# Value products from folded weights: one plain product against three rounded passes

## The edit

`wvo` becomes `wvo_hl`, two fp32r matrices: the high part is ScalarE's copy of the folded weights, the rest is VectorE's difference between them and that high part. Each of the four value products becomes three passes: high by high, low input by high weights, high input by low weights. For group 0 VectorE's copy (cN0) becomes ScalarE's copy (hN0) and VectorE's subtraction (lN0); for group 1 ScalarE's copy stays as hN1, and VectorE has a subtraction (lN1) more, after n10q. Step V11 moves behind T10q, and its copy cV11 behind c10q. The step lists follow.

```diff
-        wvo = sb("wvo", [P, H * D])
+        wvo_hl = sb("wvo_hl", [P, 2, H * D], fp32r)
...
             def values_in(t, g):
-                return pe.matmul(V_B[t][g][:, :], xT[:, t * P:(t + 1) * P], wvo[:, g * GW:(g + 1) * GW], start=True, stop=True)
+                for n, (a, b) in enumerate(((0, 0), (1, 0), (0, 1))):
+                    mm = pe.matmul(V_B[t][g][:, :], xT_hl[:, a, t * P:(t + 1) * P], wvo_hl[:, b, g * GW:(g + 1) * GW],
+                                   start=(n == 0), stop=(n == 2))
+                return mm
...
-            pe.wait_ge(dve_step, dve_at["cN0"])
+            pe.wait_ge(dve_step, dve_at["lN0"])
             done("p11k", project_split(1, 1, "k"))
...
             done("T01q", turn(0, 1, "q"))
-            pe.wait_ge(act_step, act_at["cN1"])
-            done("V11", values_in(1, 1))
             pe.wait_ge(dve_step, dve_at["n10q"])
             pe.wait_ge(act_step, act_at["c00k"])
             done("T10q", turn(1, 0, "q"))
+            pe.wait_ge(dve_step, dve_at["lN1"])
+            done("V11", values_in(1, 1))
             pe.wait_ge(act_step, act_at["c01q"])
             done("ends0", ends(0))
...
             done("ln00", act.activation(lms[:, 0, 0, :], ssq[:, 0, 0, :], ACT.Ln, bias=ev[:, 0:1]))
+            act.wait_ge(pe_step, pe_at["N0"])
+            done("hN0", act.activation(wvo_hl[:, 0, 0 * GW:1 * GW], N_B[0][:, :], ACT.Copy))
             done("decaye", act.activation(decay_e[:, :, :].rearrange("p h k -> p k h"),
...
             act.wait_ge(pe_step, pe_at["N1"])
-            done("cN1", act.activation(wvo[:, 1 * GW:2 * GW], N_B[1][:, :], ACT.Copy))
+            done("hN1", act.activation(wvo_hl[:, 0, 1 * GW:2 * GW], N_B[1][:, :], ACT.Copy))
...
+            act.wait_ge(pe_step, pe_at["T10q"])
+            done("c10q", turned(1, 0, "q"))
             act.wait_ge(pe_step, pe_at["V11"])
             done("cV11", values(1, 1))
-            act.wait_ge(pe_step, pe_at["T10q"])
-            done("c10q", turned(1, 0, "q"))
...
-            dve.wait_ge(pe_step, pe_at["N0"])
-            done("cN0", dve.tensor_copy(wvo[:, 0 * GW:1 * GW], N_B[0][:, :]))
+            dve.wait_ge(act_step, act_at["hN0"])
+            done("lN0", dve.tensor_tensor(wvo_hl[:, 1, 0 * GW:1 * GW], N_B[0][:, :],
+                                          wvo_hl[:, 0, 0 * GW:1 * GW].bitcast(fp32), ALU.subtract))
...
             done("n10q", scaled_heads(1, 0, "q"))
+            dve.wait_ge(act_step, act_at["hN1"])
+            done("lN1", dve.tensor_tensor(wvo_hl[:, 1, 1 * GW:2 * GW], N_B[1][:, :],
+                                          wvo_hl[:, 0, 1 * GW:2 * GW].bitcast(fp32), ALU.subtract))
             dve.wait_ge(dve_step, dve_at["rn11"])
             done("n11k", scaled_heads(1, 1, "k"))
```

## The computation

```python
xn = _layernorm(x)
# attention: 8 heads of 128, chunks of C = 64
q = _rms_norm(heads(xn @ Wq.T)) * qk_gain
k = _rms_norm(heads(xn @ Wk.T))
v = heads(xn @ Wv.T)
g = sigmoid(xn @ Wg.T + bg)
attn = softmax(where(mask, q @ k.T / sqrt(DK), -inf))     # inside a chunk
y = attn @ v + q @ state                                   # state: decayed sum of k.T @ v
y = y @ Wo.T
# experts: softmax over 8 experts, each takes its best 64 tokens
h = gelu(xin @ w1) @ w2
out = scatter_add(gate * h).astype(bfloat16)
return x + y + out
```

## The kernel as it stood

| what | value |
|---|---|
| time, median of 3 runs | 55.7 us |
| profiled execution, span of the slowest core | 53.2 us |
| cores in that execution | 52.1 to 53.2 us |
| TensorE busy | 44.7 us (84%) |
| VectorE busy | 34.9 us (66%) |
| ScalarE busy | 32.6 us (61%) |
| chain that ended last, by engine | PE 77%, ACT 8%, DMA 6%, DVE 2%, issue 2% |
| granted TensorE clock, die 0 and die 1 | 1.000 and 1.000 |

### Profiler output for the unedited kernel

The page is one execution under the profiler, slowest core; times in us unless marked ns, Lnnn a source line. Parts: engine busy times, 40 slices in busy tenths (PEclk is TensorE's granted clock), DMA queues, the critical chain, the costliest instruction groups (busy, mean ns, idle before and its releaser), DMA issues.

```text
span 53.2 us, 1112 instructions; the slowest of 8 cores (52.1 to 53.2 us)
## 1 busy us (share of the span) xinstructions
PE 44.7 (84%) x386; PEld 33.8 (64%) x388; DVE 34.9 (66%) x110; ACT 32.6 (61%) x111; POOL 11.3 (21%) x40
## 2 busy tenths in 40 slices
PE   0004699999999999989994999999999999999920
PEld 0002587725987695789923999785326489989910
DVE  0016868543899999998989999669775207340630
ACT  4500529756997999896999385997255760460200
POOL 4604878878874000000000000000000000000000
PEclk9999999999999999999999999999999999999999
DMA  0567999900001799999899999950000000000011
GB/s 0 126 91 200 320 271 274 373 31 0 0 6 49 145 139 188 403 320 305 259 348 265 302 320 366 360 206 3 0 0 0 0 0 0 12 0 0 0 44 55
DMA packets 3189, 7.69 MB, mean 145 GB/s; under 512 B 360, under 2 KB 1008, under 8 KB 3184
## 3 DMA queue, kind: packets, MB, share of 16 engines
q1 hardware_dynamic: 3184, 7.62, 48.5%
HBM read 7.48 MB, written 0.14 MB: 143 GB/s over the span
## 4 chain that ended last, share of the span: by engine, by line
PE 77%; ACT 8%; DMA 6%; DVE 2%; issue 2%
PE bank L398 11%; PE bank L429 7%; PE bank L441 7%; PE bank L342 7%; DMA xs_in<-xs 6%; PE bank L347 5%; PE bank L358 5%; PE bank L338 5%; PE bank L372 4%; PE bank L435 4%; ACT ex L620 4%; PE bank L363 4%; PE bank L352 3%; PE bank L381 2%; PE bank L392 2%; ACT kT L599 2%
## 5 line engine op out<-in xcount | busy, mean ns | idle before, releaser
L769 DVE SCALAR_TENSOR_TENSOR ahead<-probs_row,probs,tie 128x256 bf16<-128x256 f32 x16 | 6.7, 478 | 0.0
L398 PE MATMUL bank<-vS,AT 128*128 128x128 f32 x48 | 6.2, 279 | 0.0
L398 PEld LDWEIGHTS bank<-vS,AT 128*128 128x128 f32 x48 | 5.7, 192 | 0.1
L748 DVE TENSOR_TENSOR qk<-bank,rn 128x512 f32<-128x512 f32 x8 | 5.0, 682 | 0.0
L744 DVE TENSOR_REDUCE ssq<-sq 128x4 f32<-128x512 f32 x5 | 3.3, 682 | 2.3 <-ACT sq L589 2.3
L620 ACT ACTIVATE ex<-bank,neg_max 128x64 f32<-128x64 f32 x16 | 4.3, 369 | 0.4 <-DVE neg_max L774 0.4
L454 PE MATMUL bank<-ident,xc 128*128 128x128 f32 x1 | 0.5, 472 | 4.7 <-DVE xc L809 4.7
L358 PE MATMUL bank<-ident,qk 128*128 128x128 f32 x32 | 4.4, 274 | 0.0
L358 PEld LDWEIGHTS bank<-ident,qk 128*128 128x128 f32 x32 | 3.7, 141 | 0.8 <-DVE qk L748 0.5
L429 PE MATMUL bank<-w_in,picked 128*64 128x512 f32 x16 | 4.1, 611 | 0.0
L363 PE MATMUL bank<-wvo,xT 128*128 128x512 f32 x8 | 4.0, 606 | 0.0
(11 more groups left out here) (173 smaller groups left out, 98.3 us busy)
## 6 DMA issues: line engine op xcount, KB each, us to landing
w_in<-w SPq DMA_DIRECT2D x8, 512.0 KB, 12.3
probs_row<-probs_dram SPq DMA_DIRECT2D x2, 512.0 KB, 6.8
wqk_in<-wk_T SPq DMA_DIRECT2D x2, 256.0 KB, 4.9
wv_in<-wv SPq DMA_DIRECT2D x2, 256.0 KB, 6.6
wo_in<-wo_T SPq DMA_DIRECT2D x2, 256.0 KB, 6.6
wqk_in<-wq_T SPq DMA_DIRECT2D x2, 128.0 KB, 3.6
wqk_in<-wq_T SPq DMA_DIRECT2D x1, 256.0 KB, 5.0
xs_in<-xs SPq DMA_DIRECT2D x1, 140.5 KB, 3.0
```

The source lines that it names most:

```text
L398: mm = pe.matmul(OB[dst], AT[:, g, h, blk, :], vS[:, src, g * G + h, :], start=(first and h == 0), stop=(last and h == G - 1))
L748: return dve.tensor_tensor(qk[:, g, t, w, :].rearrange("p (h d) -> p h d", h=G), PJ[g][t][name][:, :].rearrange("p (h d) -> p h d", h=G), ...
L769: return dve.scalar_tensor_tensor(out=ahead[:, t, e, :], in0=probs_row[:, e, :], scalar=probs[:, t, e:e + 1], in1=tie[:, t, :], op0=ALU.su ...
```

## Measured

New time over old: 1.0361, so slower.

The kernel took 57.45 us (median; 57.03 to 57.91 us) against 55.85 us before: a ratio of 1.0361, with a 95% interval of 1.0298 to 1.0425. It is slower, and by more than the range held. Measured again later, beside other runs of before, the same kernel took 56.37 us against 55.20 us: 1.0205, interval 1.0151 to 1.0259, so slower again, though not clear of 2%. Ratios compare fast executions alone, so they are not those of the medians (57.45 to 55.85 us is 1.029); the trace of this second measurement is that of a slow one (57.4 us, where the others took 56.03 to 56.78 us), and only its stretches inside the kernel are compared.

The account below looks back on a forecast made before the run. TensorE and VectorE were taken to bound the stretch in turns. Scores 1.1 us later made 55.7 + 1.1 = 56.8 us, less 0.1 us for closing waits: 56.7 us, range 55.8 to 57.3 us.

Parts of the forecast that it names:

- the range: Whole kernel: 56.7 us predicted, 55.8 to 57.3 us as the range; slower by over 2% had chance 0.44.
- VectorE's list: First half of the heads: the copy becomes a subtraction after ScalarE's rounding copy, so all that follows on VectorE comes 0.63 us later.
- The sum: Scores and all behind them 1.1 us later: 55.7 + 1.1 = 56.8 us, less 0.1 us for small waits that may close.
- where T10q began: Before the scores: T10q, before at 21.65 us behind a product begun at 20.62 us, can't start before 21.9 us.
- the shorter products: Value products on TensorE: three passes take 0.70 us against 0.86 us plain, 0.16 us gained each, 0.32 us at most counting.
- in the shadow of ScalarE: V01 and V00: their gain does not count, since the next scores wait for ScalarE by 1.25 us.

## Review

### Why the change made the kernel slower, and where the prediction missed

**The main cause is V11's new place.** V11, the value product of the second tile and second head group, used to run while TensorE waited for VectorE's scaled queries; that hid it, and the next transpose, T10q, lost at most 0.1 us by it. The split needs VectorE's subtraction first, so V11 went behind T10q, where the scores wait for it. With that move alone, on plain products, the stretch from the second folding of weights to the scores grew from 3.92 to 4.76 us, by 0.84 of the 1.05 us that the whole change adds there (4.97 us), and the kernel took 56.04 us against 55.27 us (ratio 1.0221, interval 1.0109 to 1.0333). With the whole change and V11 cut to one narrow pass, the stretch fell back to 4.38 us.

**The second cost is VectorE's list, late from its start.** Its copy of group 0's folded weights, 0.69 us, became a subtraction that waits for ScalarE's copy of 0.61 us. On the slowest core it began 1.73 us behind the first folding of weights instead of 1.09 us, 0.64 us later, where the forecast said 0.63 us: that step was right. With group 0 alone changed, the second folding came 0.33 us later on an undisturbed core (one that its loads did not hold up), and the stretch behind it grew by 0.15 us. Group 1's own subtraction cost next to nothing beyond V11's place: 4.80 against 4.76 us.

**The sum was near, and short in both its parts.** The forecast said the scores come 1.1 us later and took the time as 1.0 us longer. From the start of the first folding of weights to the scores it became 1.36 us longer on the undisturbed core of each kernel (10.72 against 9.36 us) and 1.19 us in the medians of the eight cores (10.77 against 9.58 us), where late loads on cores of before hide some of it. T10q was to come 0.25 us later and came 0.39 us later; from T10q to the scores 0.86 us more was forecast and 0.97 us more measured (both on the slowest core, from the first folding). A second measurement of the kernel gave a ratio of 1.0205, which is 1.13 us (55.20 x 0.0205); as loads move the time by as much as the stretch and this figure differ, that it lies so near the forecast is in part luck.

**Step that failed: where T10q began.** The prediction took T10q's start of 21.65 us from the chain of waits, behind V11. That piece starts where the piece ahead of it ended, with the pipeline's overlap counted to V11. The timeline of the kernel before has T10q's weights loaded from 21.32 us, after 0.49 us of idle time that VectorE's scaled queries ended, and its first matmul at 21.49 us. So T10q was held by VectorE, and V11 was a filler. Read rightly, the row would have named the move as the largest cost. The expectation for the move alone, 0.45 us where 0.84 us was measured, rests on the same chain.

**Step that failed: the shorter products.** Three passes were to take 0.70 us where the plain product took 0.86 us, by the 0.233 us of a pass in the run of twelve passes that projects the queries and keys. From the first matmul to that of the next step, V10, the value product that stands ahead of the second folding, took 0.80 us in three passes and 0.86 us plain; V11 behind T10q took 0.89 us and 0.95 us. So a product on the path gave back 0.06 us and not 0.16 us. V10's share was lost, since T10q waited for VectorE, and V11's was used up by its wait for the subtraction, 0.11 us. Why a pass costs more in a group of three than in a run of twelve was not tried. The other two products, in the shadow of ScalarE, went from 1.88 us busy to 1.65 us, which moved nothing. The Trainium skill, page FP8 and Floating Point Precision, section TensorE Precision Notes, says that true FP32 takes 4 passes through the array. The projections' rows agree in size: 0.86 us for a plain product is 3.7 times 0.233 us.

**Step that failed: the range.** Its top, 57.3 us, was given without a reason and leaves 0.5 us above the sum, while the time is that of the slowest of eight cores, which starts on the middle of the kernel when its loads have landed. In the profiled execution after, the slowest core began the first folding of weights at 13.88 us, where the eight cores had a median of 12.77 us; its chain begins with 5.70 us of a load of the query weights. The same core began it at 13.27 us before, so 0.61 us of the 2.0 us between the two spans (53.2 and 55.2 us) lies ahead of the first folding and 1.36 us behind it. Everything from the second folding to the last matmul took the same on all cores in both profiled executions of the changed kernel, so by the traces the ratios of 1.0361 and 1.0205 differ by what lies ahead of it. That part of the first figure, some 0.0156 or 0.9 us (0.4 us by the medians, which are 1.60 and 1.17 us above before), isn't traced to an instruction of the change. A kernel with only the larger tile showed 1.0112 (1.0016 to 1.0208) with unchanged stretches, so a share of the tile's place in memory isn't excluded. Nor is a difference between the chips of the two measurements, as the first one's is not on record. What makes the loads land late stays open.

### What to carry to other kernels

A product that runs while its engine waits for another can be nearly free, and it stops being free when its operands come later than that wait. Before an operand is given one more step, look at the weight-load row of the instruction behind its consumer: where idle time that another engine ended stands there, as the 0.49 us here, the consumer may be a filler, and moving it can cost most of its length (0.84 us here for a product of 0.95 us). Take the price of a few passes from a run of as few passes between waits, from first matmul to next first matmul: here 0.80 to 0.89 us, against 0.70 us by the long stream and up to 0.91 us by the pieces of the chain. Compare stretches inside the kernel where the time of the slowest of eight cores is moved by its loads.

### What the runs showed that was not expected

Everything from the causal product, which adds the mask to the first scores, to the last matmul took 28.25 to 28.29 us on all eight cores of all eight traces, so a loss ahead of it, up to 1.36 us for the whole change, was handed on unchanged. The start was the opposite: the first folding of weights began anywhere between 11.12 and 13.88 us, and the second stood 5.41 to 6.92 us behind it; on cores that run the same program it began between 11.82 and 13.27 us in one execution.
